# Per-head score matmuls in four row tiles with a bank each, and PSUM banks shared anew, in a two-layer window attention kernel

## The chip, the cores and the metric

One Trainium2 chip, all 8 cores, each on 8 of the 64 images and with no traffic between them. The metric is device time in microseconds (us) of the slowest core.

## The reference, cut to what matters

Two attention layers on x of shape (64, 56, 56, 128), fp32, each added to its input:

```python
x = x + L0(gn(x))      # stream A: 7x7 windows of the image rolled by 3, mask on the last row and column of windows
x = x + L1(gn(x))      # stream B: 7x7 windows, relative position bias
# per window of 49 tokens, 4 heads of 32 channels:
qkv  = xw @ qkv_w + qkv_b
attn = softmax(q @ k.T * scale + mask_or_bias)      # 49 x 49 per head
out  = (attn @ v) @ proj_w + proj_b
```

gn is a normalisation over groups of 4 channels and the whole image, so stream A's strips of an image must be done before stream B can start on it.

## The kernel before, in words

Channels lie on the 128 partitions. The work is cut into 128 steps; a step is one strip (8 windows, 392 tokens) of one stream. The first 16 steps are stream A alone, then 96 alternate between A and B, and the last 16 are B alone. `walk` calls one `step` function per engine, with the order of each engine written out by hand; semaphores tie them together. The work is a software pipeline over five neighbouring steps: in the round of step `cur`, the engines normalise step `after` (two ahead), make K, Q, V and the scores of `nxt` (one ahead), do exponentials and sums of `cur`, transpose its probabilities, multiply `prev` with V and project `before` (two behind).

A round holds, engine by engine:

- **PE**: K and Q projections (L758, L759, L761: three fp32r products of 392 columns each), the output projection Y (L820 to L822), `attend` (L807: 32 fp32 products, one per block, window half and head, in tiles of 64 rows by 32 columns), `values` (L792), `scores` (L768: 16 products of 64x49 by 98), the transposes of the probabilities (L781). An fp32 product shows as two MATMUL records.
- **DVE**: table add, row maximum and subtraction for two pairs of heads (L641 or L647, L653, L662), row sums and reciprocals (L694, L701), normalisation (L627), statistics (L575 for stream A, L686 for the input of B), residual (L672 or L678). The mask add of stream A touches one window in four except in the last strip of an image; the bias add of B touches all.
- **ACT**: two copies of the transposed probabilities (L507), two exponentials (L498), two copies of K (L512), Q (L534), the fp32r high part of the next input (L538), V (L543), the attention output in two halves (L550), its high part (L556).
- **POOL**: the probabilities times the inverted sums, twice (L454), the low parts (L443 of the next input, L476 of the attention output).

Scores take two heads at once. K is written twice into `k_pair`, each time with one head of a pair multiplied by zero, so that a product over 64 channels against 98 columns gives two heads side by side:

```python
score_banks[half * WPAD:half * WPAD + N, hp, j * 2 * N:(j + 1) * 2 * N],
q_t[channels, win * N:(win + 1) * N],
k_pair[channels, win].rearrange("p h k -> p (h k)"), start=True, stop=True)
```

The eight PSUM banks: two for scores (one per pair of heads; V uses the second), two for the transposed probabilities (Y uses one), one each for K and Q, two for `o_banks`.

## Time and profile before

| | |
|---|---|
| median of 3 runs | 808.82 us (808.69 to 810.36) |
| profiled execution, slowest core | span 806.7 us (cores 803.0 to 806.7) |
| PE busy | 782.6 us, 97% |
| DVE busy | 715.4 us, 89% |
| ACT busy | 715.5 us, 89% |
| POOL busy | 489.9 us, 61% |
| DMA | 35 GB/s over the span |

The span runs from the first to the last instruction of the slowest core. The profiled execution's own device time was not recorded apart from its span; the median lies 2.1 us above it. All four compute engines are busy for most of the time, so the shares alone don't say which of them sets the pace: what each waits for inside one step does.

### The profile page before, as it was taken

How to read it: one execution, taken by the hardware profiler on the slowest of the kernel's cores; microseconds unless marked ns; L12 is line 12 of the kernel's file. 1: busy time of each engine (PE TensorE's matmuls, PEld its weight loads, DVE VectorE, ACT ScalarE, POOL GpSimd, SP SyncE). 2: the span in 40 equal slices, each digit the busy share in tenths (PEclk: the TensorE clock that was granted, in tenths of full speed). 3: DMA queues.
4: the chain of work that ended last, by engine and by line, in shares of the span. 5: the costliest groups of instructions: out<-in, count | busy, mean ns of one | idle time of the engine just before them, and what ended most of it. 6: DMA issues, size and time to landing. Idle time of an engine off the chain costs nothing.

```text
span 806.7 us, 37043 instructions; the slowest of 8 cores (803.0 to 806.7 us)
## 1 busy us (share of the span) xinstructions
PE 782.6 (97%) x15568; PEld 702.3 (87%) x15568; DVE 715.4 (89%) x1738; ACT 715.5 (89%) x1570; POOL 489.9 (61%) x642
## 2 busy tenths in 40 slices
PE   4799999999999999999999999999999999999996
PEld 4689898898998898988888898888889899898994
DVE  4799999999999999999999999998988988988884
ACT  0499999999999999999999999999999999999995
POOL 1266576666765756656666666656666566666563
PEclk9699999999999999999999999999999999999997
DMA  7300110011111011111101111000000000000011
GB/s 219 91 4 3 46 51 25 23 44 44 29 44 44 27 40 38 45 33 45 40 31 45 34 33 48 24 13 23 23 12 24 23 14 22 24 33 32 34 42 42
DMA packets 22317, 30.42 MB, mean 38 GB/s; under 512 B 4823, under 2 KB 21128, under 8 KB 22152
## 3 DMA queue, kind: packets, MB, share of 16 engines
q1 hardware_dynamic: 21032, 27.65, 11.0%
q8 instruction: 124, 2.03, 1.0%
q10 hardware_dynamic: 1120, 0.40, 0.2%
q14 instruction: 41, 0.34, 0.1%
HBM read 15.16 MB, written 12.85 MB: 35 GB/s over the span
## 4 chain that ended last, share of the span: by engine, by line
PE 88%; DVE 4%; ACT 3%; issue 2%; DMA 2%; ACTq 0%; POOL 0%; SPq 0%; POOLq 0%; DVEq 0%
PE low_banks L768 24%; PE low_banks L792 16%; PE low_banks L781 14%; PE o_banks L807 10%; PE k_bank L758 3%; PE q_bank L758 3%; PE low_banks L820 3%; PE q_bank L761 3%; PE k_bank L761 3%; PE low_banks L821 3%; PE k_bank L759 3%; PE q_bank L759 3%; PE low_banks L822 3%; DMA ident<-in_ident 1%; ACT probs L498 1%
## 5 line engine op out<-in xcount | busy, mean ns | idle before, releaser
L454 POOL TENSOR_TENSOR probs<-probs,inv_sums 128x392 f32<-128x392 f32 x256 | 212.4, 852 | 230.8 <-DVE inv_sums L701 230.6
L768 PE MATMUL low_banks<-k_pair,q_t 64*49 64x98 f32 x4096 | 213.2, 251 | 1.0 <-ACT q_t L534 0.2
L768 PEld LDWEIGHTS low_banks<-k_pair,q_t 64*49 64x49 f32 x4096 | 182.5, 121 | 20.3 <-issue 2.5
L476 POOL TENSOR_TENSOR o_lo<-o_t,o_hi 128x392 fp32r<-128x392 f32 x128 | 132.0, 1031 | 54.3 <-ACT o_hi L556 54.3
L507 ACT COPY probs_t<-low_banks 128x392 f32<-128x392 f32 x256 | 112.1, 488 | 45.2 <-PE low_banks L781 45.2
L662 DVE TENSOR_TENSOR logits<-low_banks,neg_max 128x392 f32<-128x392 f32 x256 | 143.5, 561 | 4.4
L653 DVE TENSOR_REDUCE neg_max<-low_banks 128x8 f32<-128x392 f32 x256 | 143.4, 560 | 4.4
L498 ACT ACTIVATE probs<-logits 128x392 f32<-128x392 f32 x256 | 138.1, 540 | 6.0 <-DVE logits L662 4.5
L694 DVE TENSOR_REDUCE sums<-probs 128x8 f32<-128x392 f32 x256 | 138.8, 542 | 3.0
L781 PE MATMUL low_banks<-ident,probs 113*128 113x113 f32 x1024 | 127.8, 268 | 1.5 <-DVE y_t L678 1.4
L443 POOL TENSOR_TENSOR xn_lo<-xn,xn_hi 128x392 fp32r<-128x392 f32 x128 | 121.0, 945 | 12.1 <-ACT xn_hi L538 12.1
L781 PEld LDWEIGHTS low_banks<-ident,probs 113*128 113x128 f32 x1024 | 100.6, 141 | 18.8 <-DVE y_t L678 1.6
L807 PEld LDWEIGHTS o_banks<-probs_t,v_sb 49*32 49x32 f32 x8192 | 86.2, 106 | 32.9 <-issue 32.9
L647 DVE TENSOR_TENSOR low_banks<-low_banks,bias_tab 128x392 f32<-128x392 f32 x128 | 72.8, 569 | 38.4 <-PE low_banks L768 38.0
L807 PE MATMUL o_banks<-probs_t,v_sb 49*32 49x49 f32 x8192 | 103.7, 212 | 0.0
L512 ACT ACTIVATE k_pair<-k_bank,b_k_pair_A,one_head 128x392 f32<-128x392 f32 x128 | 85.0, 665 | 1.8 <-PE k_bank L761 1.8
L512 ACT ACTIVATE k_pair<-k_bank,b_k_pair_B,one_head 128x392 f32<-128x392 f32 x128 | 85.7, 670 | 0.0
L543 ACT COPY v_sb<-low_banks 128x512 f32<-128x512 f32 x128 | 75.4, 589 | 5.3 <-PE low_banks L792 1.0
L792 PE MATMUL low_banks<-w_qkv_A,xn 128*128 128x128 f32 x512 | 75.4, 291 | 0.0
L538 ACT CAST xn_hi<-xn 128x392 fp32r<-128x392 f32 x128 | 66.8, 522 | 9.5 <-DVE xn L627 9.5
L792 PE MATMUL low_banks<-w_qkv_B,xn 128*128 128x128 f32 x512 | 74.1, 288 | 0.0
L556 ACT CAST o_hi<-o_t 128x392 fp32r<-128x392 f32 x128 | 66.6, 520 | 3.5
(108 smaller groups left out, 1304.1 us busy)
## 6 DMA issues: line engine op xcount, KB each, us to landing
out<-y_t SPq DMA_DIRECT2D x64, 196.0 KB, 2.1
xr<-in_x SPq DMA_DIRECT2D x56, 206.5 KB, 2.6
xr<-in_x SPq DMA_DIRECT2D x8, 295.0 KB, 2.9
bias_tab<-in_bias_rev SPq DMA_DIRECT2D x49, 0.8 KB
mask_tab<-in_mask SPq DMA_DIRECT2D x1, 196.0 KB, 5.9
w_qkv_B<-in_qkv_w_B SPq DMA_DIRECT2D x1, 192.0 KB, 6.2
w_qkv_A<-in_qkv_w_A ACTq DMA_DIRECT2D x1, 192.0 KB, 6.4
group_avg<-in_group ACTq DMA_DIRECT2D x1, 64.0 KB, 4.3
```

The costliest lines, as they stand in the source:

```text
L443: nc.gpsimd.tensor_tensor(xn_lo[:, :].rearrange("p (w q) -> p w q", q=N), windows_of(xn[st.parity]), xn_hi[:, :].bitcast(F32).rearrange("p ...
L454: nc.gpsimd.tensor_tensor(heads, heads, inv, ALU.mult).then_inc(probs_done, 1)
L476: nc.gpsimd.tensor_tensor(o_lo[:, :], o_t[:, :], o_hi[:, :].bitcast(F32), ALU.subtract)\
L498: nc.scalar.activation(dst, logits[:, hp], ACT.Exp).then_inc(exp_done, 1)
L512: nc.scalar.activation(k_pair[:, :, odd, :], k_bank[:, 0:TOK].rearrange("p (w k) -> p w k", k=N), ACT.Identity, bias=b_k_pair[st.stream][: ...
L653: nc.vector.tensor_reduce(neg_max[:, hp], score_logits(hp), AX.X, ALU.max, negate=True)\
L662: nc.vector.tensor_tensor(logits[:, hp], score_logits(hp), top, ALU.add).then_inc(shifted, 1)
L694: nc.vector.tensor_reduce(sums[:, 2 * hp:2 * hp + 2, :].rearrange("p h j -> p (h j)"), heads, AX.X, ALU.add).then_inc(sums_done, 1)
L768: last = nc.tensor.matmul(score_banks[half * WPAD:half * WPAD + N, hp, j * 2 * N:(j + 1) * 2 * N], q_t[channels, win * N:(win + 1) * N], k ...
L781: last = nc.tensor.transpose(pt_banks[:, hp, b * 128:b * 128 + PAIR_ROWS], probs[0:PAIR_ROWS, 2 * hp + h2, 2 * pp:2 * pp + 2, :].rearrange ...
L792: last = nc.tensor.matmul(v_bank[:, b * CH:(b + 1) * CH], tokens[:, b * 2 * WPAD:(b + 1) * 2 * WPAD], w[:, 2 * CH:3 * CH], start=True, sto ...
L807: last = nc.tensor.matmul(o_banks[channels, a, block * N:(block + 1) * N], v_sb[st.n % 3][keys, block, channels], probs_t[keys, h // 2, h ...
```

## The change

Scores are made one head at a time: 32 products of 32x49 by 49, where head h stands on row tile h (partitions 32h to 32h+31) and writes bank h of four score banks. K is copied once, as it is. To free two banks, K and Q use the two `o_banks`, and V and Y the two banks of the transposed probabilities; the statistics' two columns move to the Y bank. With that come new waits (K and Q wait for the copy of the attention output, `values` for the first probability copy, the transposes for V's copy and the residual), a new order on PE (V ahead of Y, scores right behind `attend`), on ACT and on DVE (sums and reciprocals behind the statistics), one copy instead of two for the attention output, which then stays in window order and is turned into rows by the high and low parts. Nothing changes on SP.

```diff
-        low_banks = ctx.enter_context(nc.psum_tensor("low_banks", [128, 4, 512], F32))
-        score_banks = low_banks[:, 0:2, :]
-        pt_banks = low_banks[:, 2:4, :]
-        q_bank, k_bank = [ctx.enter_context(nc.psum_tensor(f"{b}_bank", [128, 512], F32)) for b in ("q", "k")]
+        score_banks = ctx.enter_context(nc.psum_tensor("score_banks", [128, HEADS, 512], F32))
+        pt_banks = ctx.enter_context(nc.psum_tensor("pt_banks", [128, 2, 512], F32))
         o_banks = ctx.enter_context(nc.psum_tensor("o_banks", [128, 2, 512], F32))
-        v_bank, y_bank = score_banks[:, HP_ORDER[1], :], pt_banks[:, HP_ORDER[0], :]
-        stat_cols = k_bank[:, TOK:TOK + 2]
+        k_bank, q_bank = o_banks[:, 0, :], o_banks[:, 1, :]
+        v_bank, y_bank = pt_banks[:, HP_ORDER[0], :], pt_banks[:, HP_ORDER[1], :]
+        stat_cols = y_bank[:, 510:512]
...
-                    nc.gpsimd.tensor_tensor(o_lo[:, :], o_t[:, :], o_hi[:, :].bitcast(F32), ALU.subtract)\
+                    nc.gpsimd.tensor_tensor(in_rows(o_lo), from_windows(o_t), in_rows(o_hi).bitcast(F32),
+                                            ALU.subtract)\
...
-            def copy_keys(st, odd):
+            def copy_keys(st):
                 at_least(act, k_done, st.n + 1)
-                nc.scalar.activation(
-                    k_pair[:, :, odd, :], k_bank[:, 0:TOK].rearrange("p (w k) -> p w k", k=N), ACT.Identity,
-                    bias=b_k_pair[st.stream][:, odd:odd + 1], scale=one_head[:, odd:odd + 1]).then_inc(k_copied, 1)
+                nc.scalar.activation(k_t[:, :], k_bank[:, 0:TOK], ACT.Identity,
+                                     bias=b_qkv[st.stream][:, 1:2]).then_inc(k_copied, 1)
...
-                    for a in range(2):
-                        src = o_banks[:, a, 0:PAIRS * N].rearrange("p (w i j) -> p w i j", i=WS, j=WS)
-                        dst = o_t[:, :].rearrange("p (i w a j) -> p w a i j", w=PAIRS, a=2, j=WS)[:, :, a]
...
+                    src = o_banks[:, :, 0:PAIRS * N].rearrange("p a (w q) -> p a w q", q=N)
+                    dst = o_t[:, :].rearrange("p (w a q) -> p a w q", a=2, q=N)
...
-                    nc.scalar.copy(o_hi[:, :], o_t[:, :]).then_inc(o_hi_done, 1)
+                    nc.scalar.copy(in_rows(o_hi), from_windows(o_t)).then_inc(o_hi_done, 1)
...
-            def scores(hp):
-
-                channels = slice(2 * hp * HD, (2 * hp + 2) * HD)
-                for win in range(WINS):
-                    j, half = place(win)
-                    last = nc.tensor.matmul(
-                        score_banks[half * WPAD:half * WPAD + N, hp, j * 2 * N:(j + 1) * 2 * N],
-                        q_t[channels, win * N:(win + 1) * N],
-                        k_pair[channels, win].rearrange("p h k -> p (h k)"), start=True, stop=True)
+            def scores(st):
+
+                for j in range(PAIRS):
+                    for half in range(2):
+                        win = 4 * (j // 2) + 2 * half + j % 2
+                        tokens = slice(win * N, (win + 1) * N)
+                        for h in range(HEADS):
+                            channels = slice(h * HD, (h + 1) * HD)
+                            last = nc.tensor.matmul(
+                                score_banks[half * WPAD:half * WPAD + N, h, j * KPAD:j * KPAD + N],
+                                q_t[channels, tokens], k_t[channels, tokens],
+                                start=True, stop=True)
                 last.then_inc(scores_done, 1)
```

The order of the instructions on PE, from the output projection to the transposes of one step in the alternating part, before:

```order
L820 MATMUL low_banks<-o_hi,w_proj_hi_A 128x392 [waits o_hi_done,o_lo_done,pt_copied,y_taken]
L821 MATMUL low_banks<-o_hi,w_proj_lo_A 128x392
L822 MATMUL low_banks<-o_lo,w_proj_hi_A 128x392
L807 MATMUL o_banks<-probs_t,v_sb 32x49 [waits o_copied,pt_copied]
L807 MATMUL o_banks<-probs_t,v_sb 32x49 x31
L792 MATMUL low_banks<-w_qkv_B,xn 128x128 [waits shifted]
L792 MATMUL low_banks<-w_qkv_B,xn 128x128 x3
L768 MATMUL low_banks<-k_pair,q_t 49x98 [waits q_copied,k_copied]
L768 MATMUL low_banks<-k_pair,q_t 49x98 x7
L768 MATMUL low_banks<-k_pair,q_t 49x98 [waits v_copied]
L768 MATMUL low_banks<-k_pair,q_t 49x98 x7
L781 MATMUL low_banks<-ident,probs 128x113 [waits probs_done,y_taken]
```

and the same stretch of PE now (lines of the changed kernel: L801 is `values`, L827 to L829 Y, L816 `attend`, L777 scores, L790 transposes):

```order
L801 MATMUL pt_banks<-w_qkv_B,xn 128x128 [waits v_copied,pt_copied]
L801 MATMUL pt_banks<-w_qkv_B,xn 128x128 x3
L827 MATMUL pt_banks<-o_hi,w_proj_hi_A 128x392 [waits o_hi_done,o_lo_done,y_taken,pt_copied]
L828 MATMUL pt_banks<-o_hi,w_proj_lo_A 128x392
L829 MATMUL pt_banks<-o_lo,w_proj_hi_A 128x392
L816 MATMUL o_banks<-probs_t,v_sb 32x49 [waits pt_copied,v_copied,q_copied,k_copied]
L816 MATMUL o_banks<-probs_t,v_sb 32x49 x31
L777 MATMUL score_banks<-k_t,q_t 49x49 [waits shifted]
L777 MATMUL score_banks<-k_t,q_t 49x49 x31
L790 MATMUL pt_banks<-ident,probs 128x113 [waits probs_done,y_taken,v_copied]
```

V has moved ahead of Y, and nothing stands between the 32 products of `attend` and the 32 of the scores, which are no longer in two halves.

On DVE, from the last subtraction of one step to the table add of the next, before:

```order
L662 TENSOR_TENSOR logits<-low_banks,neg_max 128x392 [waits max_done]
L694 TENSOR_REDUCE sums<-probs 128x8 [waits exp_done]
L627 TENSOR_SCALAR xn<-x1r,cur_mean_B,cur_rstd_B 128x8x49 [waits x1_padded,stats_cur_B,v_done]
L701 RECIPROCAL inv_sums<-sums 128x8 [waits probs_done,sums_done]
L694 TENSOR_REDUCE sums<-probs 128x8 [waits exp_done]
L701 RECIPROCAL inv_sums<-sums 128x8 [waits probs_done,sums_done]
L686 BN_STATS bn_B<-x1r 128x6 [waits y_taken]
L678 SCALAR_TENSOR_TENSOR y_t<-low_banks,b_proj_B,x1r 128x392 [waits y_stored0,y_done]
```

and now (L668 subtraction, L631 normalisation, L693 statistics, L701 sums, L708 reciprocal, L685 residual):

```order
L668 TENSOR_TENSOR logits<-score_banks,neg_max 128x392 [waits max_done]
L631 TENSOR_SCALAR xn<-x1r,cur_mean_B,cur_rstd_B 128x8x49 [waits x1_padded,stats_cur_B,v_done]
L693 BN_STATS bn_B<-x1r 128x6 [waits y_taken]
L701 TENSOR_REDUCE sums<-probs 128x8 [waits exp_done]
L708 RECIPROCAL inv_sums<-sums 128x8 [waits probs_done,sums_done]
L701 TENSOR_REDUCE sums<-probs 128x8 [waits exp_done]
L708 RECIPROCAL inv_sums<-sums 128x8 [waits probs_done,sums_done]
L685 SCALAR_TENSOR_TENSOR y_t<-pt_banks,b_proj_B,x1r 128x392 [waits y_stored0,y_done]
```

Normalisation and statistics now stand ahead of the first sum, and the first reciprocal right behind its own sum.

## Rows read from the trace of the kernel before

**Rows 1.** Slowest core: us from first to last instruction, mean granted TensorE clock.
```profile
core 2: 806.7 us, clock 0.983
```
**Rows 2.** Page, chain of work that ended last, shares of the span by engine.
```profile
PE 88%; DVE 4%; ACT 3%; issue 2%; DMA 2%; ACTq 0%; POOL 0%; SPq 0%; POOLq 0%; DVEq 0%
```
**Rows 3.** Waits over the whole span: us in total, times, longest us.
```profile
POOL probs L454 <- DVE inv_sums L701: 230.6, 127, 4.7
...
DVE low_banks L647 <- PE low_banks L768: 38.0, 56, 1.2
```
**Rows 4.** PE in one step: start us, us, line, op, operands, count.
```profile
407.95 0.99 PE L781 MATMUL low_banks<-ident,probs 113*128 113x113 f32 x8
...
408.71 0.43 PE L758 MATMUL k_bank<-xn_hi,w_hi_A 128*128 128x392 f32 x1
...
409.86 0.34 PE L820 MATMUL low_banks<-o_hi,w_proj_hi_B 128*128 128x392 f32 x1
...
410.49 0.81 PE L807 MATMUL o_banks<-probs_t,v_sb 49*32 49x49 f32 x64
...
411.23 1.16 PE L792 MATMUL low_banks<-w_qkv_A,xn 128*128 128x128 f32 x8
...
412.32 1.67 PE L768 MATMUL low_banks<-k_pair,q_t 64*49 64x98 f32 x32
...
413.92 0.99 PE L781 MATMUL low_banks<-ident,probs 113*128 113x113 f32 x8
```
**Rows 5.** Windows: busy us (x instructions) of PE, PEld, DVE, ACT, POOL; PEclk, DMA share, GB/s.
```profile
32.50:80.50 48.00, 47.78 (x908) 42.97 (x907) 44.55 (x112) 43.49 (x98) 29.09 (x37) 0.98 0.05 14
118.88:548.40 429.52, 428.80 (x8652) 385.00 (x8647) 398.19 (x964) 398.71 (x877) 271.65 (x350) 1.00 0.12 36
548.40:692.00 143.60, 143.60 (x2913) 129.18 (x2912) 126.35 (x303) 133.58 (x295) 91.68 (x120) 1.00 0.06 20
692.00:787.50 95.50, 95.45 (x1941) 85.91 (x1940) 84.69 (x198) 89.32 (x195) 59.53 (x73) 1.00 0.09 33
```
**Rows 6.** Groups by form, the scores' and attend's weight loads: busy us, mean ns | idle before.
```profile
L768 PEld LDWEIGHTS low_banks<-k_pair,q_t 64*49 64x49 f32 x4096 | 182.5, 121 | 20.3 <-issue 2.5
...
L807 PEld LDWEIGHTS o_banks<-probs_t,v_sb 49*32 49x32 f32 x8192 | 86.2, 106 | 32.9 <-issue 32.9
```
**Rows 7.** PE in a window of 0.3 us at the start of another attend.
```profile
404.52 0.45 PE L807 MATMUL o_banks<-probs_t,v_sb 49*32 49x49 f32 x33
```
**Rows 8.** Groups by form: a DVE subtraction, K copies of stream B; idle last.
```profile
L662 DVE TENSOR_TENSOR logits<-low_banks,neg_max 128x392 f32<-128x392 f32 x256 | 143.5, 561 | 4.4
...
L512 ACT ACTIVATE k_pair<-k_bank,b_k_pair_B,one_head 128x392 f32<-128x392 f32 x128 | 85.7, 670 | 0.0
```
**Rows 9.** DVE in one step with the bias table, columns as in rows 4.
```profile
407.31 0.57 DVE L647 TENSOR_TENSOR low_banks<-low_banks,bias_tab 128x392 f32<-128x392 f32 x1 [0.19 <-PE low_banks L768]
...
409.93 0.57 DVE L662 TENSOR_TENSOR logits<-low_banks,neg_max 128x392 f32<-128x392 f32 x1
410.42 0.55 DVE L694 TENSOR_REDUCE sums<-probs 128x8 f32<-128x392 f32 x1
410.88 0.48 DVE L627 TENSOR_SCALAR xn<-x1r,cur_mean_B,cur_rstd_B 128x392 f32<-128x392 f32 x1
411.27 0.20 DVE L701 RECIPROCAL inv_sums<-sums 128x8 f32<-128x8 f32 x1
...
412.05 0.52 DVE L686 BATCH_NORM_STATS2 bn_B<-x1r 128x6 f32<-128x392 f32 x1
412.49 0.61 DVE L678 SCALAR_TENSOR_TENSOR y_t<-low_banks,b_proj_B,x1r 128x392 f32<-128x392 f32 x1
413.27 0.27 DVE L641 TENSOR_TENSOR low_banks<-low_banks,mask_tab 128x98 f32<-128x98 f32 x1 [0.18 <-PE low_banks L768]
```
**Rows 10.** POOL in one step, columns as in rows 4.
```profile
411.55 1.66 POOL L454 TENSOR_TENSOR probs<-probs,inv_sums 128x392 f32<-128x392 f32 x2 [1.27 <-DVE inv_sums L701]
...
413.16 0.94 POOL L443 TENSOR_TENSOR xn_lo<-xn,xn_hi 128x392 fp32r<-128x392 f32 x1
```

More of the change, by code:

```diff
@@ L33 @@
 WPAD = 64
+KPAD = N
 WINS = SIDE // WS
@@ L496, in exponentials @@
                 hp = HP_ORDER[k]
-                dst = probs[:, 2 * hp:2 * hp + 2].rearrange("p h j k -> p j h k")[:, :, :, 0:N]
-                nc.scalar.activation(dst, logits[:, hp], ACT.Exp).then_inc(exp_done, 1)
+                nc.scalar.activation(probs[:, 2 * hp:2 * hp + 2, :, 0:N], logits[:, 2 * hp:2 * hp + 2], ACT.Exp)\
+                    .then_inc(exp_done, 1)
             def copy_probs(st, k):
@@ L526, in step @@
                     copy_probs(prev, 1)
-                for half in range(2):
-                    if cur is not None:
-                        exponentials(cur, half)
-                    if nxt is not None:
-                        copy_keys(nxt, half)
-                if nxt is not None:
-                    at_least(act, q_done, nxt.n + 1)
-                    nc.scalar.activation(q_t[:, :], q_bank[:, 0:TOK], ACT.Identity, bias=b_q_scaled[nxt.stream][:, :],
-                                         scale=SCALE[nxt.stream]).then_inc(q_copied, 1)
+                at_phase(prev, (MEAN, VAR), stat_copy(act), order="BA")
+                if nxt is not None:
+                    copy_keys(nxt)
+                if cur is not None:
+                    exponentials(cur, 0)
+                if nxt is not None:
+                    copy_queries(nxt)
+                if cur is not None:
+                    exponentials(cur, 1)
                 if after is not None:
@@ L546, in step @@
                     at_least(act, o_lo_done, prev.n)
[L547 to L554 removed]
+                    src = o_banks[:, :, 0:PAIRS * N].rearrange("p a (w q) -> p a w q", q=N)
+                    dst = o_t[:, :].rearrange("p (w a q) -> p a w q", a=2, q=N)
+                    nc.scalar.activation(dst, src, ACT.Identity, bias=b_qkv[prev.stream][:, 2:3])\
+                        .then_inc(o_copied, 1)
+                    at_least(act, o_copied, prev.n + 1)
                     at_least(act, y_done, prev.n)
[L556 removed]
+                    nc.scalar.copy(in_rows(o_hi), from_windows(o_t)).then_inc(o_hi_done, 1)
             walk(step)
@@ L639, in add_table @@
                     table = mask_tab[:, (last * PAIRS + first) * N:(last + 1) * PAIRS * N]
-                    table = bass.AP(table.tensor, table.offset, [table.ap[0], [N, PAIRS - first], [0, 2], [1, N]])
-                    nc.vector.tensor_tensor(scores[:, first:], scores[:, first:], table, ALU.add).then_inc(biased, 1)
+                    table = bass.AP(table.tensor, table.offset, [table.ap[0], [0, 2], [N, PAIRS - first], [1, N]])
+                    scores = scores[:, :, first:]
+                    nc.vector.tensor_tensor(scores, scores, table, ALU.add).then_inc(biased, 1)
                 else:
@@ L721, in step @@
                 at_phase(cur, (CHAN,), lambda phase, s, image: channel_stats(s, image))
+                if cur is not None:
+                    sum_probs(cur, 0)
+                    invert_sums(cur, 0)
+                    sum_probs(cur, 1)
+                    invert_sums(cur, 1)
                 if before is not None:
@@ L826, in step @@
                 if nxt is not None:
-                    at_phase(prev, (MEAN, VAR), stat_copied(pe))
                     at_least(pe, hi_done, nxt.n + 1)
+                    if before is not None:
+                        at_least(pe, o_copied, before.n + 1)
                     project(nxt, k_bank, 1).then_inc(k_done, 1)
                     project(nxt, q_bank, 0).then_inc(q_done, 1)
+                if nxt is not None:
+                    if prev is not None:
+                        at_least(pe, pt_copied, 2 * prev.n + 1)
+                    values(nxt)
+                if prev is not None:
+                    at_least(pe, pt_copied, 2 * prev.n + 2)
+                at_phase(prev, (MEAN, VAR), stat_copied(pe))
                 if before is not None:
-                    project_outputs(before, prev)
+                    project_outputs(before)
+                if nxt is not None:
+                    at_least(pe, k_copied, nxt.n + 1)
+                    at_least(pe, q_copied, nxt.n + 1)
                 if prev is not None:
@@ L835, in step @@
                 if nxt is not None:
-                    values(nxt)
-                    at_least(pe, k_copied, 2 * nxt.n + 2)
-                    at_least(pe, q_copied, nxt.n + 1)
+                    at_least(pe, shifted, 2 * nxt.n)
+                    scores(nxt)
+                if nxt is not None:
+                    at_least(pe, v_copied, nxt.n + 1)
+                if before is not None:
+                    at_least(pe, y_taken, before.n + 1)
                 group_averages(pe, cur)
-                if nxt is not None:
-                    scores(HP_ORDER[0])
-                    at_least(pe, v_copied, nxt.n + 1)
-                    scores(HP_ORDER[1])
                 if cur is not None:
-                    if before is not None:
-                        at_least(pe, y_taken, before.n + 1)
                     transpose_probs(cur, 0)
```

75 lines of the change are left out of this document (31 added, 44 removed).

## The prediction

> **What bounds the kernel now.** I first read the span of the slowest core [rows 1] and the chain of waits [rows 2]: PE holds 88% of the chain, every other engine under 5%. The list of waits says the same from the other side: POOL waits 230.6 us for DVE, which costs nobody anything, and DVE waits 38.0 us for the scores [rows 3]. Then one step on PE [rows 4]: from one block of transposes (407.95) to the next (413.92) is 5.97 us, and each block starts where the last one ends. Start to start the blocks take: transposes 0.76, K and Q 1.15, Y 0.63, attend 0.74, V 1.09, scores 1.60. So PE sets the pace, and 128 steps of 5.97 are 764.2 of the 806.7 us. The windows [rows 5] show how near the next engine is: per step, DVE is busy 5.54 us in stream A alone (44.55 x 5.97 / 48.00), 5.53 in the alternating part with all statistics (the first 72 of its 96 steps), 5.25 in its last 24 (no more input statistics) and 5.29 in B alone. ACT's 398.71 gives 5.54, POOL's 271.65 gives 3.78. Whatever PE is given, only some 0.4 us of it can be cashed before DVE is the bound.
>
> **The change part by part.**
>
> *Scores.* Removed: a block of 1.60 us. Added: 32 products, 64 records of 49 columns, on eight tiles (four row tiles by two column tiles). The nearest row is attend [rows 4], also 64 records of 49 columns on eight tiles, though two row tiles by four column tiles: 0.74 to the start of the next block, the change of tiling included. A weight load of 49 columns takes 121 ns against attend's 106 [rows 6]; eight rounds of the eight tiles by 0.015 add 0.12. I take **0.86**. Lower bound: attend's first 33 records start within a window of 0.28 us [rows 7], which twice over is about 0.55. Upper bound: the old 1.60, if row tiles do not run side by side. I take the value beside attend because it has the same count of records and tiles.
>
> Attend's 64 records of 49 columns start within 0.74 us, less than 12 ns apart, so short products cost little each. Against that stands a rule of the Trainium skill, "TensorEngine Tiling (Array Packing)", Instruction Overhead: each matmul has about 60 cycles of overhead, and one should not take the tiling factor from a dimension that is already small, as this change does with 98 to 49 columns. By it, as an estimate, 64 records of 60 cycles at 2.4 GHz are 1.6 us. Its result is the third rival below; attend's row does not agree with it here.
>
> *V.* It moves from between two blocks of smaller tiles to right behind Q, so it loses the change of tiling and its slow first record: 1.09 becomes about 0.89 (estimate; bounds 0.85 and 1.09). One change of tiling fewer; Y keeps its 0.63.
>
> *PE in sum*: 0.76 + 1.15 + 0.89 + 0.63 + 0.74 + 0.86 = 5.03 a step, 0.94 less. Alone that would be 120 us.
>
> *K copied once, the output copied once.* ACT loses a 0.67 us copy [rows 8] and one start: 5.54 becomes about 4.8. ACT is not the bound; worth nothing. If it doubled its output high part (0.5 us) it would still stand under DVE.
>
> *Low part with strided reading on POOL.* Between 1.0 (unchanged) and 2.0 us (double); POOL waits 230.6 / 127 = 1.8 us a step for DVE [rows 3], which hides either. Taken at nothing.
>
> *Shared banks.* K and Q wait for the copy of the attention output. Between attend and the next K stand scores and transposes, 1.6 us, and ACT has the time: nothing. The transposes wait for the residual (their bank holds Y). Behind it stand the transposes and with them the next K, Q and everything else on PE. I expect PE to stand about 0.6 us a step here; that is slack that PE has now (5.71 less 5.03) and costs nothing until PE is the bound again. V waits for the first copy of the transposed probabilities and attend for both: 1.9 us of K, Q and V cover 0.9 of copies.
>
> *DVE.* Same work and same shapes, over two banks instead of one. Added: the first reciprocal stands right behind its sum, not behind the normalisation. Before, sum to residual took 412.49 - 410.42 = 2.07 [rows 9]; now normalisation 0.39, statistics 0.44, sum 0.58, reciprocal 0.12, sum 0.54, reciprocal 0.12 are 2.19: +0.12. The table add no longer waits for scores, so it can start before the residual ends, as the others do: -0.06. Some seven starts wait for DVE's own last result, 4.4 / 256 = 0.017 us each [rows 8]: +0.12 that busy time leaves out. Together busy + 0.18: 5.72, 5.71, 5.43, 5.47 in the four parts. Bounds: -0.1 (all hidden) and +0.15.
>
> *The loop over two steps.* A second limit runs through four engines. First reciprocal to POOL 0.28 (411.27 to 411.55), two multiplications 1.61 (to 413.16) [rows 9, 10], low part of the input 0.95, start 0.06: 2.90 until the third K product may run. On PE: four of six projection products 0.77, V 0.89, Y 0.63, attend 0.74, scores 0.86, and 0.10 until DVE sees the last one (attend shows 0.81 where the next block starts at 0.74 [rows 4]): 3.99. On DVE from the table add to the next first reciprocal: 2.62 to the last subtraction, 0.49, then 0.39, 0.44, 0.58 [rows 9]: 4.52. The loop closes after two steps: 11.41, or **5.70 a step** wherever B's table is in it, 5.66 in A alone, 5.48 in B alone (no statistics). This ties with DVE's own 5.71, so neither has slack.
>
> *Sum.* A alone 16 x 5.77 (0.05 for friction of the first, slower steps) = 92.3; 72 x 5.71 = 411.1; 24 x 5.70 = 136.8; B alone 16 x 5.47 = 87.5; together 727.7 against 764.2: **36.5 us less**. The head hangs on loads and the tail is three half-filled steps; both unchanged. The profiled execution would go from 806.7 to 770.2. The median of the runs lies 2.1 us above that execution, so I forecast **772 us**.
>
> **The rivals.**
>
> 1. *DVE alone decides, and does better than I sum it.* If scores take 0.55 and the reordering hides its gaps, steps are 5.62, 5.61, 5.55 and 5.37: 89.9 + 403.9 + 133.2 + 85.9 = 712.9, 757 us. For it: most DVE starts overlap the instruction before. Against: two sums followed at once by their reciprocals can't. 7%.
> 2. *Scores right behind attend run slower than attend does.* Attend follows three long products, during which weights can be loaded ahead; the scores follow 64 short records. After the 33 in 0.28 us, attend's other 31 take 0.46 [rows 7, 4], so a slowdown is there. Block midway between 0.74 and 1.60, 1.17: loop 11.72, steps 5.86, A alone 5.82, B alone 5.64, 746 in all, 791 us. 12%.
> 3. *Row tiles don't run side by side* (slower). Then the block is two column tiles at a time, as before, with the same columns: 1.60. The loop becomes 12.15, 6.08 a step, 6.03 in A alone and 5.86 in B alone: 774 in all, **819 us**. The new order turns the scores' whole length into DVE's wait, since both halves now come at once and the transposes wait for the residual. The change loses from a block of 1.39 us on (loop 11.94). For it: attend has only two row tiles, and 64 records on four column tiles alone would explain most of its 0.74. Against: its first records start faster than that. This is also where the rule on the 60 cycles leads, by the same row arithmetic. 8%.
> 4. Something that no row shows, in either direction (DVE slower over two banks, a lower granted clock because PE now pauses: the alternating part was at 1.00 without pauses [rows 5]). 3%.
>
> **How the numbers follow.** The forecast has 70%, 761 to 783 us by the bounds on DVE. The range takes in the better part of rival 1 and rival 2: 760 to 791. What a measurement of this kernel can tell from no change is about 0.2%, 1.6 us. Faster by more: the forecast, rivals 1 and 2 and part of 4, 0.90. Within: 0.02. Slower: rival 3 and part of 4, 0.08.
>
> **What the changed profile would show.** Right: 64 score records in a block of about 0.86; PE busy in the eighties of per cent with idle time ahead of the transposes, released by DVE's residual; DVE above 93%, DVE's lines in the chain of waits where PE's were; a step of 5.71 in the alternating part and 5.47 at the end; ACT near 4.8 a step. Wrong: a scores block over 1.2; table adds that wait more than 0.2 us for scores; DVE instructions on the score banks longer than their 0.56; a POOL low part over 2 us; granted clock under 1.00 in the middle.

## The result and the profile after

The changed kernel takes **869.6 us** (median of 4 runs, 867.4 to 872.7) against 808.9 (808.7 to 810.4) on the same chip: 1.075 times the time of before, with a 95% interval of 1.072 to 1.077. Forecast were 772 us and faster. Executions in which one die ran at a lower clock and longer than the other (one of e7, e8 and e9 each, one of the kernel before) stand in no time or ratio here.

The first two parts of the page of the changed kernel, its queue of instruction fetches and its chain of waits:

```profile
span 865.5 us, 45218 instructions; the slowest of 8 cores (857.2 to 865.5 us)
## 1 busy us (share of the span) xinstructions
PE 722.9 (84%) x19664; PEld 638.8 (74%) x19664; DVE 719.9 (83%) x1726; ACT 628.9 (73%) x1314; POOL 479.9 (55%) x642
...
q8 instruction: 157, 2.57, 1.3%
...
PE 52%; DVE 29%; issue 15%; DMA 2%; POOL 1%; ACTq 0%; SPq 0%; POOLq 0%; DVEq 0%; ACT 0%
```

PE's busy time fell from 782.6 to 722.9 us as it should, DVE's stayed (715.4 to 719.9). No engine is full. What is new is "issue", time in which an engine waited for nothing that the profile shows: 15% of 865.5 us, where [rows 2] had 2%.

A step in which nothing goes amiss, on PE (columns as in rows 4):

```profile
399.76 0.72 PE L801 MATMUL pt_banks<-w_qkv_A,xn 128*128 128x128 f32 x5
400.24 0.43 PE L827 MATMUL pt_banks<-o_hi,w_proj_hi_B 128*128 128x392 f32 x1
...
400.95 0.81 PE L816 MATMUL o_banks<-probs_t,v_sb 49*32 49x49 f32 x64
401.68 0.84 PE L777 MATMUL score_banks<-k_t,q_t 32*49 32x49 f32 x64
403.01 1.14 PE L790 MATMUL pt_banks<-ident,probs 113*128 113x113 f32 x8 [0.48 <-DVE y_t L685]
...
405.25 1.05 PE L801 MATMUL pt_banks<-w_qkv_B,xn 128*128 128x128 f32 x8
406.06 0.43 PE L827 MATMUL pt_banks<-o_hi,w_proj_hi_A 128*128 128x392 f32 x1
```

64 score records take 0.84 us, V 0.81 (405.25 to 406.06), and PE stands 0.48 us ahead of the transposes for DVE's residual; from one Y (400.24) to the next (406.06) it is 5.82 us. That is 0.11 us over the 5.71 that was predicted. Fourteen microseconds later, PE and then DVE:

```profile
413.94 0.64 PE L777 MATMUL score_banks<-k_t,q_t 32*49 32x49 f32 x41
416.66 0.58 PE L777 MATMUL score_banks<-k_t,q_t 32*49 32x49 f32 x23 [2.08 <-issue]
```
```profile
414.14 0.58 DVE L685 SCALAR_TENSOR_TENSOR y_t<-pt_banks,b_proj_B,x1r 128x392 f32<-128x392 f32 x1
417.30 0.27 DVE L646 TENSOR_TENSOR score_banks<-score_banks,mask_tab 128x98 f32<-128x98 f32 x1 [2.57 <-PE score_banks L777]
```

PE stops after 41 of the 64 score records, in the middle of a block that waits for no semaphore, for 2.08 us. DVE, whose table add needs the last of them, stands 2.57 us. The DMA queues in two short windows half a microsecond ahead of that gap (414.03 to 414.10 us, where a transfer starts, and 413.90 to 414.03 us just before), the changed kernel:

```profile
DMA packets 1, 0.02 MB, mean 234 GB/s; under 512 B 0, under 2 KB 0, under 8 KB 0
...
q8 instruction: 1, 0.02, 114.5%
```
```profile
DMA packets 0, 0.00 MB, mean 0 GB/s; under 512 B 0, under 2 KB 0, under 8 KB 0
```

The transfer that starts at 414.05 us is an instruction fetch. 2.57 MB in 157 packets are 16.4 KB each; over PE's 2 x 19,664 records they are 65 bytes a record, so a packet holds some 250 instructions. Before there were 124 packets of the same size. PE goes on 2.6 us after the start of this one. The waits over the span:

```profile
PEld score_banks L777 <- issue: 75.2, 42, 2.5
PE score_banks L777 <- issue: 69.8, 40, 2.4
DVE score_banks L652 <- PE score_banks L777: 49.9, 39, 2.8
...
DVE score_banks L646 <- PE score_banks L777: 40.3, 28, 3.3
...
PE pt_banks L790 <- DVE y_t L685: 25.5, 32, 1.5
```

DVE waits 49.9 + 40.3 = 90.2 us for the scores, in 67 waits; the 37 of them that end within 2 us of the end of a gap in the scores hold 71.5 us. The span missed its forecast by 865.5 - 770.2 = 95.3 us. The steps say the same, from K's first product to that of the next step: 6.52 us in A alone, 6.45 and 6.45 in the two alternating parts, 6.26 in B alone, against the 5.77, 5.71, 5.70 and 5.47 of the sum; 16 x 0.75 + 72 x 0.74 + 24 x 0.75 + 16 x 0.79 = 95.9. The clock shows a second thing (windows, columns as in rows 5):

```profile
130.00:560.00 430.00, 367.78 (x10263) 325.00 (x10262) 373.08 (x897) 326.94 (x685) 249.16 (x330) 0.95 0.12 35
600.00:700.00 100.00, 89.62 (x2407) 79.93 (x2411) 84.00 (x198) 76.85 (x161) 57.51 (x77) 0.91 0.05 18
```

A granted clock of 0.95 and 0.91, where [rows 5] had 1.00: after some pauses PE runs at 1.2 instead of 2.4 GHz, for 113 us of the span in all (30 before). Products of 392 columns then start over 0.3 us apart instead of 0.18; that is 13% of them, before 1%.

The trace lets both be sized, stalls and clock. From Y's first product in one step to that in the next there are 127 stretches:

| what lies in the stretch | stretches | mean length, us | mean gap, us | over 5.80, us in all |
|---|---|---|---|---|
| no gap in the scores, full clock | 77 | 5.80 | | |
| a gap, full clock | 19 | 6.86 | 1.6 | 20 |
| a gap, low clock for a part | 20 | 8.49 | 1.9 | 54 |
| no gap, low clock for a part | 11 | 6.30 | | 5 |

A gap thus costs 1.1 us where the clock stays up and 2.7 where it falls. As an estimate from this table, with 0.3 us of the 2.7 for the longer gap, the low clock itself has 20 x 1.3 + 5, some 30 of the 79 us, the gaps some 50; the other 15 or so are the clean step, 0.1 us over the forecast.

### The profile page after: what moved, and what is told of

Same layout as the page of the kernel before. It is cut to its first block, busy times and chain, and to the rows that moved or that the text cites. A ratio compares the mean times of both kernels' runs of the same rounds, so it can differ in the third digit from the quotient of the medians.

```text
span 865.5 us, 45218 instructions; the slowest of 8 cores (857.2 to 865.5 us)
## 1 busy us (share of the span) xinstructions
PE 722.9 (84%) x19664; PEld 638.8 (74%) x19664; DVE 719.9 (83%) x1726; ACT 628.9 (73%) x1314; POOL 479.9 (55%) x642
## 3 DMA queue, kind: packets, MB, share of 16 engines
q8 instruction: 157, 2.57, 1.3%
## 4 chain that ended last, share of the span: by engine, by line
PE 52%; DVE 29%; issue 15%; DMA 2%; POOL 1%; ACTq 0%; SPq 0%; POOLq 0%; DVEq 0%; ACT 0%
PE pt_banks L790 10%; PE pt_banks L801 9%; PE score_banks L777 8%; PE o_banks L816 6%; DVE sums L701 6%; DVE neg_max L658 6%; PE o_banks L767 5%; PE o_banks L764 4%; PE o_banks L765 4%; DVE score_banks L652 4%; DVE logits L668 3%; DVE xn L631 2%; DVE y_t L685 2%; DVE bn_B L693 2%; PE pt_banks L827 2%
## 5 line engine op out<-in xcount | busy, mean ns | idle before, releaser
L518 ACT COPY probs_t<-pt_banks 128x392 f32<-128x392 f32 x256 | 119.5, 487 | 151.9 <-PE pt_banks L790 145.6
L790 PE MATMUL pt_banks<-ident,probs 113*128 113x113 f32 x1024 | 145.0, 281 | 46.8 <-DVE y_t L685 25.5
L777 PE MATMUL score_banks<-k_t,q_t 32*49 32x49 f32 x8192 | 116.4, 217 | 70.0 <-issue 69.8
L790 PEld LDWEIGHTS pt_banks<-ident,probs 113*128 113x128 f32 x1024 | 109.5, 149 | 64.7 <-issue 49.8
L777 PEld LDWEIGHTS score_banks<-k_t,q_t 32*49 32x49 f32 x8192 | 95.2, 119 | 83.7 <-issue 75.2
L668 DVE TENSOR_TENSOR logits<-score_banks,neg_max 128x392 f32<-128x392 f32 x256 | 143.7, 561 | 4.4
L658 DVE TENSOR_REDUCE neg_max<-score_banks 128x8 f32<-128x392 f32 x256 | 143.6, 561 | 4.4
L701 DVE TENSOR_REDUCE sums<-probs 128x8 f32<-128x392 f32 x256 | 136.8, 534 | 6.4 <-ACT probs L508 4.7
L652 DVE TENSOR_TENSOR score_banks<-score_banks,bias_tab 128x392 f32<-128x392 f32 x128 | 72.8, 568 | 50.6 <-PE score_banks L777 49.9
L816 PEld LDWEIGHTS o_banks<-probs_t,v_sb 49*32 49x32 f32 x8192 | 86.4, 106 | 33.5 <-issue 33.3
L816 PE MATMUL o_banks<-probs_t,v_sb 49*32 49x49 f32 x8192 | 104.0, 212 | 0.3 <-issue 0.3
L559 ACT COPY v_sb<-pt_banks 128x512 f32<-128x512 f32 x128 | 75.3, 588 | 2.1 <-PE pt_banks L801 2.0
L801 PEld LDWEIGHTS pt_banks<-w_qkv_A,xn 128*128 128x128 f32 x512 | 73.7, 209 | 0.0
L801 PE MATMUL pt_banks<-w_qkv_A,xn 128*128 128x128 f32 x512 | 73.5, 291 | 0.0
L801 PE MATMUL pt_banks<-w_qkv_B,xn 128*128 128x128 f32 x512 | 71.7, 286 | 0.0
L646 DVE TENSOR_TENSOR score_banks<-score_banks,mask_tab 128x98 f32<-128x98 f32 (+1 forms) x128 | 38.1, 298 | 40.3 <-PE score_banks L777 40.3
L801 PEld LDWEIGHTS pt_banks<-w_qkv_B,xn 128*128 128x128 f32 x512 | 71.5, 204 | 0.0
```

What stands on the lines that cost most here:

```text
L518: nc.scalar.copy(dst, src).then_inc(pt_copied, 1)
L658: nc.vector.tensor_reduce(neg_max[:, 2 * hp:2 * hp + 2, :], score_logits(hp), AX.X, ALU.max, negate=True)\
L668: nc.vector.tensor_tensor(logits[:, 2 * hp:2 * hp + 2], score_logits(hp), top, ALU.add)\
L701: nc.vector.tensor_reduce(sums[:, 2 * hp:2 * hp + 2, :].rearrange("p h j -> p (h j)"), heads, AX.X, ALU.add).then_inc(sums_done, 1)
L777: last = nc.tensor.matmul(score_banks[half * WPAD:half * WPAD + N, h, j * KPAD:j * KPAD + N], q_t[channels, tokens], k_t[channels, tokens] ...
L790: last = nc.tensor.transpose(pt_banks[:, hp, b * 128:b * 128 + PAIR_ROWS], probs[0:PAIR_ROWS, 2 * hp + h2, 2 * pp:2 * pp + 2, :].rearrange ...
```

## The experiments

Two theories. **Supply (S)**: PE's instructions arrive in the pieces of 16.4 KB, and a run of short records uses a piece up before the next is there. **Dependencies (D)**: the shared banks and new waits cost the time. Each kernel was timed beside the kernel before (806.6 to 810.4 us throughout); ratios are to it.

**e1, half of attend.** The changed kernel without two of attend's four blocks, so 32 of its 64 records are left out.

```diff
-                for block in range(PAIRS):
+                for block in range(PAIRS // 2):
```

> The changed kernel without half of attend (blocks 0 and 1 of 4 only, so half of the attention output is not computed). Theory S (supply of PE's instructions: they arrive in pieces of 16.4 KB, 256 instructions; a piece is asked for when only some 30 to 55 short records are left, and is usable about 2.6 us later): a step has 64 fewer instructions and the run of short records is 96 instead of 128, so PE's idle time put down to issue falls from some 120 us to under 40 and the time to 765 to 805 us. Theory D (the shared banks and the new waits hold PE up): all waits are still there, PE's work was not the bound, so at least 850 us.

Measured 788.0 us, 0.974 (0.972 to 0.977). Gaps over 0.25 us inside the scores block fell from 40 with 69.8 us to 9 with 11.4 us. No wait on a bank was touched. It also takes 0.40 us off attend (0.74 to 0.34), which by the prediction's loop over two steps is worth 0.20 us a step, 26 us in all; the time fell by 82. S holds, D falls as the main cause.

**e2, paired scores in the changed frame.** Banks, waits and orders of the change, but the two-head scores of before, with K copied twice.

```diff
-                        for h in range(HEADS):
-                            channels = slice(h * HD, (h + 1) * HD)
+                for hp in HP_ORDER:
+                    channels = slice(2 * hp * HD, (2 * hp + 2) * HD)
...
-                                score_banks[half * WPAD:half * WPAD + N, h, j * KPAD:j * KPAD + N],
-                                q_t[channels, tokens], k_t[channels, tokens],
+                                score_banks[half * WPAD:half * WPAD + N, hp, j * 2 * N:(j + 1) * 2 * N],
+                                q_t[channels, tokens], k_pair[channels, win].rearrange("p h k -> p (h k)"),
```

> The changed kernel's banks, waits and orders, but the scores of before: two heads per product, 16 products of 98 columns, one row tile of 64 after the other, K copied twice. Theory S: 256 instructions a step and a scores block of 1.60 us, hardly any idle time for issue, so the price of the forecast's third rival: 805 to 822 us. Theory D: banks, waits and orders are those of the changed kernel and PE has more work: over 860 us.

Measured 830.6 us, 1.027 (1.023 to 1.030): 8.6 us over the range of S, and further under D's. Nothing stalls inside the scores; steps are 6.2 us in the alternating part. The frame itself costs here, which my sum had at nothing. PE and ACT, the first line a step earlier:

```profile
400.58 1.27 PE L788 MATMUL score_banks<-k_pair,q_t 64*49 64x98 f32 x32
...
406.17 0.34 PE L840 MATMUL pt_banks<-o_lo,w_proj_hi_A 128*128 128x392 f32 x1
406.83 0.37 PE L827 MATMUL o_banks<-probs_t,v_sb 49*32 49x49 f32 x26 [0.32 <-issue]
```
```profile
404.59 1.25 ACT L525 ACTIVATE k_pair<-o_banks,b_k_pair_B,one_head 128x392 f32<-128x392 f32 x2 [1.14 <-PE o_banks L778]
405.73 0.53 ACT L510 ACTIVATE probs<-logits 128x392 f32<-128x392 f32 x1
406.15 0.58 ACT L533 ACTIVATE q_t<-o_banks,b_q_scaled_B 128x392 f32<-128x392 f32 x1
```

Attend writes the banks that hold K and Q, so it waits until ACT has copied Q (406.15 + 0.58 = 406.73), behind two K copies and an exponential. In the changed kernel K is copied once and this wait is 0.3 us in all.

The scores block is 1.27 us of busy time and not the 1.67 of [rows 4], with the same 32 records on one row tile after the other. Their order differs: before, two windows of one half come one after the other, now the halves (the two column tiles) alternate at every product. The change brought that order with it, and nobody had given it a price. No run changes the order alone.

**e3, before with narrow products.** Each product of 98 columns cut into two of 49 in the same tile: as many instructions as the change, nothing else of it.

```diff
+                    for h in range(2):
+                        last = nc.tensor.matmul(
+                            score_banks[half * WPAD:half * WPAD + N, hp, (j * 2 + h) * N:(j * 2 + h + 1) * N],
...
+                            k_pair[channels, win, h, :], start=True, stop=True)
```

> The kernel before with each score product of 98 columns cut into two of 49 on the same tile: the same columns, banks, waits and orders, only 64 more instructions a step. Theory S: issue stalls appear as in the changed kernel, where a piece is asked for during attend or the first scores: 840 to 890 us. Theory D: 808 to 815 us.

Measured 867.3 us, 1.072 (1.069 to 1.075). The time lies where S put it and the reason is not S's: not one gap. The block itself is longer (PE, one step):

```profile
413.98 0.81 PE L808 MATMUL o_banks<-probs_t,v_sb 49*32 49x49 f32 x64
414.72 1.16 PE L793 MATMUL low_banks<-w_qkv_A,xn 128*128 128x128 f32 x8
415.81 2.14 PE L769 MATMUL low_banks<-k_pair,q_t 64*49 64x49 f32 x64
417.88 0.99 PE L782 MATMUL low_banks<-ident,probs 113*128 113x113 f32 x8
```

417.88 - 415.81 = 2.07 us for 64 records, eight of them in a row on one tile before the next, where 32 of twice the width took 1.60 [rows 4], and attend's 64 on eight tiles take 0.74. So the changed kernel's 45,000 instructions alone stall nothing; how fast they are used up must matter.

**e4, e2 over two row tiles.** The loop over pairs of heads goes innermost.

```diff
-                for hp in HP_ORDER:
-                    channels = slice(2 * hp * HD, (2 * hp + 2) * HD)
-                    for j in range(PAIRS):
-                        for half in range(2):
+                for j in range(PAIRS):
+                    for half in range(2):
...
+                        for hp in HP_ORDER:
+                            channels = slice(2 * hp * HD, (2 * hp + 2) * HD)
```

> As e2_pairs_one_row_tile, but the two pairs of heads alternate, so that two row tiles of 64 and two column tiles run side by side: 16 products, 256 instructions a step. Theory S: a scores block of 0.8 to 0.95 us without issue stalls: 765 to 785 us, under both kernels. Theory D: over 855 us. If 64-row tiles don't run side by side: as e2.

Measured 823.8 us, 1.018 (1.016 to 1.021), far over S's range and far under D's: the block falls from 1.27 to 0.90 us, but attend still waits for the Q copy.

```profile
419.13 0.90 PE L788 MATMUL score_banks<-k_pair,q_t 64*49 64x98 f32 x32
```

Set beside the changed kernel this is the plainest comparison: the same banks, waits and order, a scores block about as short, one K copy more, but 32 score records instead of 64. There are 4 gaps in the scores (4.4 us) instead of 40 (69.8 us), and it is 46 us faster.

**e5, e4 with banks of their own for K and Q.** They take the place of two score banks that e4 leaves unused; attend no longer waits for the copies of K and Q, and K not for the attention output.

```diff
-        k_bank, q_bank = o_banks[:, 0, :], o_banks[:, 1, :]
+        kq_banks = ctx.enter_context(nc.psum_tensor("kq_banks", [128, 2, 512], F32))
+        k_bank, q_bank = kq_banks[:, 0, :], kq_banks[:, 1, :]
```

> As e4_pairs_two_row_tiles, but K and Q have two banks of their own again (paired scores need only two), so K waits for no output copy and attend for no K and Q copy. In e4's steps attend stood 0.3 us for the Q copy behind two K copies and an exponential. If that chain through ACT is what holds e4 at 6.13 us a step: 775 to 800 us. If e4 is held by issue stalls and the slower clock behind them: 815 to 825 us.

Measured 802.6 us, 0.993 (0.992 to 0.995): 21 us from this edit, the price of the shared banks where K is copied twice. It is 2.6 us over its range; PE now waits for the residual and for V's copy.

**e6, before with two row tiles.** The kernel before, V in the second transpose bank, the pairs of heads alternating product by product.

```diff
-        v_bank, y_bank = score_banks[:, HP_ORDER[1], :], pt_banks[:, HP_ORDER[0], :]
+        v_bank, y_bank = pt_banks[:, HP_ORDER[1], :], pt_banks[:, HP_ORDER[0], :]
...
+                        for hp in HP_ORDER:
+                            channels = slice(2 * hp * HD, (2 * hp + 2) * HD)
```

> The kernel before with one idea alone: V goes to the second bank of the transposed probabilities, and the 16 score products of 98 columns alternate between the two pairs of heads, so that 2 x 2 tiles run side by side; all orders as before. Instructions a step as before (247). Scores block 0.90 instead of 1.60: PE 5.27 a step, DVE then sets the pace at 5.6: 770 to 795 us. If alternating row tiles brings issue stalls: over 800 us. If the transposes' wait for V's copy takes the gain: 800 to 810 us.

Measured 793.2 us, 0.982 (0.980 to 0.984), in range: the block falls from 1.67 to 0.90 us busy, with 32 records instead of 64. Not all of it is the second row tile's: the halves alternate here too, which by e2 (1.27) is about half of it.

**e7, heads outermost.** The changed kernel with the loop over heads outside, so that neighbours share a row tile.

```diff
+                for h in range(HEADS):
+                    channels = slice(h * HD, (h + 1) * HD)
+                    for j in range(PAIRS):
+                        for half in range(2):
...
-                        for h in range(HEADS):
```

> The changed kernel with the same 32 score products in another order: head outermost, so only two tiles run side by side, at the pace of e3 (block of about 2.07 us instead of 0.77). Theory S: the same instructions a step, but no run of short records any more: gaps inside the scores block fall from 70 us to under 5, and the time is below the changed kernel's 870 although PE works 1.3 us a step more: 830 to 860 us. Theory D (waits, banks) or plain PE work: the longer block adds to it: over 900 us.

The runs gave 898.4 and 907.4 us, ratio 1.118 (1.110 to 1.126); S's time and its bound on the gaps both missed, and one of the two lies in D's range, over 900.

```profile
421.09 1.26 PE L777 MATMUL score_banks<-k_t,q_t 32*49 32x49 f32 x64
```

The block takes 1.26 us, not the 2.07 of e3 that I had reckoned with: in e3 neighbours share a tile, here the two column tiles alternate, as in e2. Its gaps are 38 with 49.3 us, 1.3 us each instead of 1.75: shorter by what the block grew (0.4). Gaps that shrink as work grows are a deadline, not a cost per gap.

**e8, a longer attend in the kernel before.** 16 attend products are repeated into columns nobody reads: 96 records in a row, none of the change's banks or waits.

```diff
-                for block in range(PAIRS):
+                for block, to in ((0, 256), (1, 320)) + tuple((b, b * N) for b in range(PAIRS)):
```

> The kernel before with 16 of attend's products made a second time, into columns that nobody reads, ahead of the others: 64 more instructions a step as in e3, but as short records at attend's pace (96 in a row). Theory S: gaps inside or right behind attend, which e3 did not have: over 880 us. If only the work counts: 32 records x 0.0115 = 0.37 us a step, 47 us: 850 to 860 us.

Measured 879.7 us, in one execution: just under S's 880, 20 over what the work alone was to cost. By its work alone a step would be 5.97 + 0.37 = 6.34; it is 6.52 in the alternating part, with 7 gaps (10.3 us) inside attend and 8 (7.0 us) inside V. The time alone settles little, with one execution whose other cores took 858 to 874 us. The gaps settle more: each core has 3 to 10 inside attend. The stall comes without any of the change's dependencies, though here it is the smaller part of the loss.

**e9, e6 with attend ahead of Y.** Covers Y's wait for POOL's low part.

```diff
-                if before is not None:
-                    project_outputs(before, prev)
                 if prev is not None:
                     attend(prev)
+                if before is not None:
+                    project_outputs(before, prev)
```

> This kernel is e6 (the kernel before with V in the second transpose bank and the paired scores alternating over two row tiles) with attend ahead of Y on PE. In e6 Y waited 0.26 us a step for POOL's low part of the attention output; attend in front covers it. PE's own blocks are then about 0.76 + 1.15 + 0.74 + 0.63 + 1.00 + 0.85 = 5.13 a step and DVE is next at 5.6. Supply of instructions (S): 64 records of attend, 3 wide products and 4 of V ahead of 32 records of scores, under one 256-instruction piece a step, so no stall; 775 to 790 us. Rival, dependencies (D): if the wait for POOL was cover for another (attend waiting for the second probability copy right behind Q), the step stays at 5.85 and the time at 790 to 800.

Measured **778.4 us**, 0.962 (0.961 to 0.963), the fastest of all and in range. PE in one step, then the page's busy times:

```profile
399.89 0.81 PE L810 MATMUL o_banks<-probs_t,v_sb 49*32 49x49 f32 x64
...
402.27 0.90 PE L770 MATMUL low_banks<-k_pair,q_t 64*49 64x98 f32 x32
403.12 0.99 PE L783 MATMUL low_banks<-ident,probs 113*128 113x113 f32 x8
...
405.12 0.81 PE L810 MATMUL o_banks<-probs_t,v_sb 49*32 49x49 f32 x64
```
```profile
PE 700.4 (90%) x15568; PEld 612.9 (79%) x15568; DVE 706.2 (91%) x1738; ACT 701.2 (90%) x1570; POOL 489.9 (63%) x642
```

Three engines at 90%; steps of 5.74 us in the alternating part.

**e10, e12 and e11: work between attend and scores.** The changed kernel; V (e10), Y (e12) or both (e11) move between the two runs of short records. All three take cover from attend's wait for the Q copy, so they can't be fast; what they test is the gap. The move of e10:

```diff
-                if nxt is not None:
-                    if prev is not None:
-                        at_least(pe, pt_copied, 2 * prev.n + 1)
-                    values(nxt)
...
                 if prev is not None:
                     attend(prev)
+                if nxt is not None:
+                    if prev is not None:
+                        at_least(pe, pt_copied, 2 * prev.n + 1)
+                    values(nxt)
```

> This is the changed kernel with one move on PE: the four products of V stand between attend and the scores instead of ahead of Y. Work, banks and waits stay; the 128 short records of attend and scores are now parted by 0.8 us of V. Attend, which waits for the Q copy because its banks hold K and Q, loses 0.8 us of cover for that wait, so it should stand about 1 us a step more: loop of two steps 11.41 + 0.95, steps about 6.2, near 830 us if nothing stalls. Supply of instructions (S): a piece that is fetched while attend runs has V's 0.8 us and attend's wait of 1 us to arrive, so gaps over 0.3 us inside the scores block fall from 70 us to under 10 and those that are left are shorter than 1 us on average; 815 to 850 us, faster than or near the changed kernel's 870 in spite of the added wait. Dependencies (D): gaps inside the scores block don't depend on where V stands, so 60 to 70 us of them stay and the new wait comes on top: over 890.

Measured 896.9 us, 1.111 (1.106 to 1.115). This went against S as I had put it: 50 gaps with 58.7 us stay where it allowed 10 us, and the time is in D's range. But they are shorter, 1.17 us each, and eight in ten again end 2.3 to 2.8 us after a fetch starts, all of them 2.2 to 2.9. S had the wrong latency, so a version with numbers (S2) went against gaps of a fixed size.

> The changed kernel with V and Y both between attend and the scores. In the changed kernel, e1, e7, e8 and e10 every gap inside attend or the scores ended 2.3 to 2.8 us after the start of the last fetch of instructions on the core, whatever its own length (means 1.75 in the changed kernel, 1.17 in e10). Supply with this constant latency (S2): Y adds 0.55 to 0.63 us of work between fetch and scores, so the gaps inside the scores block are shorter by that, 0.5 to 0.7 us on average and at most 35 us in all, still ending 2.3 to 2.8 us after a fetch starts. The attend in front of Y and V waits longer for the Q copy, which costs what the gaps give back: 870 to 905 us. Rival (R), gaps of a fixed size that belong to the scores themselves (four row tiles and a bank for each head): their mean stays at 1.2 us or more, their sum at 50 us or more, and the time goes over 910.

> The changed kernel with Y alone between attend and the scores (0.6 us apart instead of 1.1 as in e10 or none). Supply with a constant latency (S2): gaps inside the scores block of 1.75 - 0.6, 1.15 us on average (1.0 to 1.35), 40 to 65 us in all, each ending 2.3 to 2.8 us after a fetch starts; steps of about 6.15 without them, 870 to 895 us. Rival (R), a fixed size: mean 1.6 us or more as in the changed kernel, over 900 us.

Measured 946.1 us, 1.169 (1.168 to 1.171), for e11 and 914.5, 1.131 (1.129 to 1.133), for e12: both times too high for S2 and in the range that I had given to gaps of a fixed size (over 910, over 900). Attend's own wait for the Q copy grew more than I allowed, so the times can't part the two; the gaps can. The waits of e11, then of e12:

```profile
PE o_banks L816 <- issue: 139.9, 108, 1.7
...
PE score_banks L777 <- issue: 38.1, 54, 1.1
```
```profile
PE score_banks L777 <- issue: 72.7, 50, 2.1
...
PE o_banks L816 <- issue: 33.5, 93, 0.7
```

The gaps: 1.75 us on average with nothing between (69.8 / 40), 1.45 with Y (72.7 / 50), 1.17 with V, 0.71 with both (38.1 / 54). They shrink with what is put between: Y's 0.6 us takes 0.3 off, V's 0.8 us 0.6, both together 1.0. That is less than S2 said for e12 (1.45 against 1.0 to 1.35; sum 72.7 against 65) and just outside its range for e11 (0.71 against 0.5 to 0.7; sum 38 against 35). A fixed size is ruled out.

**One number beside all of them**, worked out after the runs from the records' start times (80 to 780 us, slowest core): the shortest time in which PE started 125 MATMUL records (about one piece; 122 lie between two fetches in the median of before, e1, e2, e6 and e9), the shortest time between two fetches, and the gaps in the scores.

| kernel | fastest 125 records, us | closest fetches, us | gaps in the scores: mean us, count |
|---|---|---|---|
| after | 1.33 | 3.57 | 1.75, 40 |
| e7 | 1.75 | 3.40 | 1.30, 38 |
| e12 | 2.01 | 3.41 | 1.45, 50 |
| e10 | 2.33 | 3.33 | 1.17, 50 |
| e11 | 2.83 | 3.43 | 0.71, 54 |
| e8 | 3.00 | 3.39 | 0.4, 2 (7 in attend) |
| e3 | 3.40 | 3.57 | none |
| e1 | 3.89 | 3.71 | 1.3, 9 |
| before | 5.97 | 3.76 | none |

In none of the fourteen kernels did two fetches of that stretch start less than 3.3 us apart (3.2 on any of the eight cores). Where PE uses 125 records up faster than that, it stalls, by the difference to 3.4 within 0.4 us; where it doesn't, it hardly stalls. This rule was fitted after the runs, and it misses the 7 gaps inside attend of e8, which last 1.5 us each where it gives 0.4. And of the gaps over 0.3 us inside attend or scores (39 in the changed kernel, 37, 8, 8, 50, 53 and 50 in e7, e1, e8, e10, e11, e12), nine in ten or more of each kernel, in e1 six of eight, end 2.2 to 2.9 us after the last fetch on the core began, whose own transfer takes 0.9 to 1.4 us. With a fetch every 5.5 us (865.5 / 157), chance would put one in eight there. The Trainium skill, "Runtime: NRT & Kernel Launch", Instruction fetch mechanics, says that an engine's instructions are refilled in 16 KiB blocks of 256 instructions, the next fetched while the current one runs, and that this is mostly hidden. The size agrees with the 16.4 KB and some 250 instructions a packet here, and the hiding with the kernel before; in the changed kernel it is not hidden, and there the measurement decides.

## Why the prediction was wrong, point by point

- **Scores block 0.86 us**: near as a duration, 0.77 to the start of the next block, as the sum counted it:

```profile
407.51 0.84 PE L777 MATMUL score_banks<-k_t,q_t 32*49 32x49 f32 x64
408.28 0.38 PE L298 MATMUL pt_banks<-spreads,group_avg 128*128 128x2 f32 x2
```

- **The third rival** did not come: row tiles run side by side. Its price was too high as well, for with the new order of halves one row tile at a time takes 1.27 us busy (e2), not 1.67. The Trainium skill's 60 cycles a matmul ("TensorEngine Tiling (Array Packing)", Instruction Overhead), by which, as an estimate, 64 records would take 1.6 us, are off here too. **V** 0.81 against 0.89.
- **K and the output copied once**: ACT 326.94 us over 430 / 6.45 = 66.7 steps is 4.9 a step (4.8 forecast). **Low part on POOL** 0.985 us for the attention output (bounds 1.0 to 2.0), hidden. **PE ahead of the transposes**: 0.48 (0.6). **DVE**: 373.08 / 66.7 = 5.59 busy a step (5.53), its instruction on the new banks 0.561 as before.
- **The step that failed is "The loop over two steps"**: it took "scores 0.86, and 0.10 until DVE sees the last one". Every term of the loop was an engine's work or a semaphore; the supply of instructions was no term, though attend and scores side by side are 128 records in 1.57 us (400.95 to 402.52). The sum should have had about 0.7 us a step more: of DVE's 90.2 us of wait for the scores 71.5 stand behind a gap. The order listing showed the adjacency; the trace of before had no such stall to read, but its 124 fetches in 128 steps were there.
- **Rival 2** named the right place, "scores right behind attend", and the wrong mechanism: a slower pace in every block, 791 us. The blocks run at full pace, and about one in three stops dead.
- **"Shared banks: nothing"** holds for the changed kernel (attend waits 0.3 us in all) and was luck of its balance: with K copied twice the shared banks for K and Q cost 21 us (e4 to e5), and with Y, V or both moved from ahead of attend PE stands 33.5, 53.6 or 139.9 us there.
- **Clock**: rival 4's "lower granted clock because PE now pauses" came, 0.91 to 0.95 in the middle, for the most part in steps with a stall. Its share of the 95 us is some 30 by the estimate above; no run parts it from the stalls.
- **Open**: 15 to 74 records lie between the start of a fetch and the stall in the changed kernel (8 in 10 of them), while before PE started up to 82 within 2.3 us of one without a stop; why a fetch starts where it does, no run shows. The 9 gaps of e1 (3.89 us), the 4 of e4 and 1 of 1.0 us in e9 lie outside the rule of the table. No run changes the supply of instructions and nothing else.

## What to carry to other kernels

Before splitting products into more, smaller ones, take the densest stretch of 250 instructions on PE (its weight loads counted, here 122 to 125 MATMUL records) and compare its duration with 3.4 us, about the closest that two instruction fetches came here; what is missing can come as a stall in the middle of a block, paid in full where another engine waits for its last record. Prefer the tiling that gives the same parallelism with fewer records: two row tiles of 98 columns (32 records, 0.90 us) were as good as four of 49 (64 records, 0.84), needed no shared banks and gave, with attend ahead of Y, 778 us instead of 870.

## What the hardware showed that I had not expected

- Idle time "<- issue" in the middle of a block without semaphores went with a late instruction fetch: up to 2.4 us, ending 2.4 to 2.6 us after the fetch started in the median of each of the seven kernels that have such gaps in numbers.
- 64 records of 49 columns take 0.84 us busy on eight tiles, 1.26 where two column tiles alternate on a row tile of 32 (e7), and 2.14 where neighbours share a tile of 64 rows (e3); 32 of 98 columns take 1.67 with pairs of products in one tile, 1.27 with the column tiles alternating (e2), and 0.90 over two row tiles (e4, e6). The order in which products visit the tiles counts beside their number.
- In windows with such stalls the granted clock of PE was 0.91 to 0.95 on average instead of 1.00, though PE was 84% busy over the span.
